# First layer of a two-layer transformer: low halves ahead of maxima, maxima within one step, banks dealt 3/2/3

### What is the reference?

```python
x = x + _layernorm(_L0_attn_ref(_layernorm(x), Wq, Wkv, Wo))
x = x + _layernorm(_L0_ffn_ref(_layernorm(x), q_scales, q_vals, bias))
x = x + _layernorm(_L1_attn_ref(_layernorm(x), ...))      # untouched
x = x + _layernorm(_L1_ffn_ref(_layernorm(x), ...))       # untouched

def _L0_attn_ref(hidden_states, Wq, Wkv, Wo):   # (4, 512, 512), 32 heads of 16, one key/value head
    q = (hidden_states @ Wq).reshape(b, s, NUM_HEADS, HEAD_DIM)
    kv = hidden_states @ Wkv
    k, v = (kv[..., :HEAD_DIM], kv[..., HEAD_DIM:])
    scores = jnp.einsum('bqhd,bkd->bhqk', q, k) * scale
    scores = jnp.where(causal, scores + slopes * (key position - query position), -jnp.inf)
    attn = jax.nn.softmax(scores, axis=-1)
    out = jnp.einsum('bhqk,bkd->bqhd', attn, v).reshape(b, s, h)
    return out @ Wo
```

### Which lines change?

Maxima: TensorE turns them before the later "others" of the step and before the fifth pieces, not after; ScalarE and VectorE split them in the same step and not in the next. VectorE does a pair's low weight halves ahead of the reductions and not behind them. SyncE issues the queries of a group one step later in its order, which puts them behind the maxima of the group before. Exponents have two banks, the rest three. Half of the 24 query transfers of group 0 are issued by ScalarE. The joining of the keys on VectorE moves to the end of its step.

```diff
-            fillings["rest"] += others(n)
+            fillings["rest"] += others(n)[:1]
             if n % GP == 0 and 0 <= n // GP - 1 < NG:
                 fillings["rest"].append(("m", n // GP - 1))
+            fillings["rest"] += others(n)[1:]
...
-        groups = {"s": banks[0:3], "x": banks[3:6], "rest": banks[6:8], "end": banks[0:6]}
+        groups = {"s": banks[0:3], "x": banks[3:5], "rest": banks[5:8], "end": banks[0:5]}
...
                     # SyncE, stack_queries
-                    for h in range(8):
+                    for h in range(8 if g else 4):
...
                     # SyncE, the steps
-                    g, r = divmod(n + 4, GP)
+                    g, r = divmod(n + (4 if n < 0 else 3), GP)
                     if r == 0 and 0 <= g < NG:
                         stack_queries(g)
...
                     # TensorE, the steps
+                    if n % GP == 0 and 0 <= n // GP - 1 < NG:
+                        turn_maxima(n // GP - 1)
                     for u in extra[1:]:
                         fill(u)
                     turn(n, 4)
-                    if n % GP == 0 and 0 <= n // GP - 1 < NG:
-                        turn_maxima(n // GP - 1)
...
                     # ScalarE
+                def stack_first_queries():
+
+                    act.wait_ge(s_qd, 1)
+                    act.wait_ge(s_st, 2)
+                    for h in range(4, 8):
+                        for lo, r in ((0, 16), (1, 32), (0, 48)):
+                            to = 64 * (h % 2) + r
+                            act.dma_start(qs[to:to + E0, 0, h // 2, :],
+                                          qq[lo][h * E0:(h + 1) * E0, 0, :]).then_inc(s_qs[0], 16)
...
-                        if i == 0 and (n - 1) % GP == 0 and 0 <= (n - 1) // GP - 1 < NG:
-                            maxima_hi((n - 1) // GP - 1)
                         if i == 2 and 0 <= n - V_LAG < NP:
                             copy_heads(n - V_LAG)
                         if i == 3:
                             for u in extra[:1]:
                                 evacuate(u)
+                        if i == 3 and n % GP == 0 and 0 <= n // GP - 1 < NG:
+                            maxima_hi(n // GP - 1)
...
+                    if n == -4:
+                        stack_first_queries()
...
                     # VectorE; join_keys(b) is the second part of stack_keys
+                    if 0 <= n - X_LAG - 1 < NP:
+                        weights_lo(n - X_LAG - 1, 0)
                     if 0 <= n < NP:
                         maximise(n, (0, 1))
                     if 0 <= n - X_LAG - 1 < NP:
-                        weights_lo(n - X_LAG - 1, 0)
-                    if (n - 1) % GP == 0 and 0 <= (n - 1) // GP - 1 < NG:
-                        maxima_lo((n - 1) // GP - 1)
+                        weights_lo(n - X_LAG - 1, 1)
                     if 0 <= n < NP:
                         maximise(n, (2, 3))
                     for u in extra[:1]:
                         evacuate(u)
-                    if 0 <= n - X_LAG - 1 < NP:
-                        weights_lo(n - X_LAG - 1, 1)
                     if 0 <= n < NP:
                         maximise(n, (4,))
+                    if n % GP == 0 and 0 <= n // GP - 1 < NG:
+                        maxima_lo(n // GP - 1)
...
+                    if at(n, FRONT["K"]) is not None:
+                        join_keys(at(n, FRONT["K"]))
```

More of the change, by code:

```diff
@@ L904, in stack_keys, with join_keys @@
                     dve.tensor_tensor(kk[1][:, :], bank_of(u)[:, :], kk[0][:, :], ALU.subtract).then_inc(s_kd, 1)
+                def join_keys(b):
                     if b >= 1:
```

### What did one profiled run look like?

How to read it: one execution, slowest core, us unless ns; L and a number is a source line. 1 busy time by engine, 2 the same in 40 slices (tenths; PEclk the granted TensorE clock), 3 DMA queues, 4 the chain that set the end, 5 groups by cost and what they waited for, 6 DMA issues and landing times. The chain is left out here.

```text
span 2355.3 us, 46322 instructions
## 1 busy us (share of the span) xinstructions
PE 2064.9 (88%) x17280; PEld 1235.7 (52%) x17280; DVE 1777.3 (75%) x3704; ACT 1393.8 (59%) x3030; POOL 961.6 (41%) x966
## 2 busy tenths in 40 slices
PE   7576787878765579999999999999999999988998
PEld 3254454545542245666666666666565656643443
DVE  5587888888855377787778787877787878877665
ACT  3354455554643377777768777777777777752222
POOL 1076667766883133323332333332333333343221
PEclk9789898989977789999999999999999999999999
DMA  6100010000101334543545444434444444430100
GB/s 229 39 14 28 15 48 12 31 28 14 39 2 45 109 75 68 95 86 68 95 86 96 82 72 95 86 68 94 84 95 72 85 81 87 86 94 19 36 19 36
DMA packets 394817, 153.70 MB, mean 65 GB/s; under 512 B 363153, under 2 KB 374033, under 8 KB 392545
## 3 DMA queue, kind: packets, MB, share of 16 engines
q1 hardware_dynamic: 394592, 150.73, 29.5%
HBM read 48.69 MB, written 11.53 MB: 26 GB/s over the span
## 5 line engine op out<-in xcount | busy, mean ns | idle before, releaser
L1633 POOL TENSOR_TENSOR q_in_sbuf<-q_in_sbuf,sinq 128x512 f32<-128x512 f32 x128 | 162.5, 1269 | 724.2 <-ACT q_in_sbuf L1765 603.1
L1777 ACT ACTIVATE xp<-xp,nm 128x128 f32<-128x128 f32 (+3 forms) x512 | 281.3, 550 | 200.4 <-DVE nm L1858 200.4
L793 ACT ACTIVATE weights<-bank,unit 128x512 f32<-128x512 f32 x320 | 210.6, 687 | 255.7 <-PE bank L596 254.4
L1742 ACT ACTIVATE probs_hi<-xp,rl 128x128 f16<-128x128 f32 (+3 forms) x512 | 245.2, 550 | 64.6 <-DVE rl L1878 64.6
L1829 DVE SCALAR_TENSOR_TENSOR probs_lo<-xp,rl,probs_hi 128x128 f16<-128x128 f32 (+3 forms) x512 | 282.3, 612 | 0.0
L517 POOL CAST weights_hi<-weights 128x1024 f16<-128x1024 f32 (+1 forms) x192 | 215.7, 1137 | 139.2 <-ACT weights L793 127.3
L1837 DVE TENSOR_TENSOR q1T_lo<-qf,q1T_hi 128x512 f16<-128x512 f32 x128 | 88.4, 690 | 226.6 <-ACT q1T_hi L1756 226.6
L1858 DVE CUSTOM_DVE_ANT_0 xp<-bank,mask,cs 128x128 f32<-128x128 f32 (+3 forms) x512 | 250.2, 544 | 0.0
L1659 PE MATMUL bank<-p1T_hi,v_hi 128*128 128x128 f16 x1280 | 222.3, 220 | 2.7 <-DMA p1T_lo<-probs_lo 2.6
L1659 PE MATMUL bank<-p1T_hi,v_lo 128*128 128x128 f16 x1280 | 222.2, 220 | 0.0
L1659 PE MATMUL bank<-p1T_lo,v_hi 128*128 128x128 f16 x1280 | 222.2, 220 | 0.0
(11 more groups left out here) (317 smaller groups left out, 5796.0 us busy)
## 6 DMA issues: line engine op xcount, KB each, us to landing
raw_q<-in_wq SPq DMA_DIRECT2D x8, 1024.0 KB, 6.2
raw_o<-in_wo SPq DMA_DIRECT2D x8, 1024.0 KB, 6.1
x_front<-in_x SPq DMA_DIRECT2D x4, 1024.0 KB, 7.0
q_stack<-q_hi SPq DMA_DIRECT2D x256, 16.0 KB, 1.8
xb<-in_x SPq DMA_DIRECT2D x4, 1024.0 KB, 5.5
wup<-in_wup SPq DMA_DIRECT2D x3, 1024.0 KB, 11.2
fused_scratch<-fused SPq DMA_DIRECT2D x12, 256.0 KB, 2.9
x_scratch<-xb SPq DMA_DIRECT2D x3, 1024.0 KB, 4.2
```

What stands on the lines that cost most here:

```text
L793: act.activation(px[:, p % 2, i, :], bank_of(("x", p, i))[:, :], ACT.Exp, scale=unit[:, 0:1]).then_inc(s_ed, 1)
L1633: pool.tensor_tensor(qs[:, i % 2, :], qs[:, i % 2, :], rope["sink" if u[0] == "k" else "sinq"][:, :], ALU.mult).then_inc(s_rot, 1)
L1742: ins = act.activation(pr[0][:, m % 2, c], xp[:, m % 3, c], ACT.Copy, scale=rl[:, m % 3, t:t + 1])
L1777: ins = act.activation(x, x, ACT.Exp, scale=-1.0, bias=nm[:, m % 3, t:t + 1], accum_out=ls[:, m % 3, t:t + 1])
```

### How long did it take before?

| | us |
|---|---|
| median of 3 runs | 2362.86 |
| range of the runs | 2359.07 to 2364.68 |
| profiled execution, its own time | 2357.08 |
| its span in the profile | 2355.3 |
| VectorE busy | 1777.3 (75%) |
| TensorE busy | 2064.9 (88%) |
| ScalarE busy | 1393.8 (59%) |
| GpSimd busy | 961.6 (41%) |

### What did the forecast say?

VectorE was taken as the nearer limit, with 106 us idle in the first layer's steps. Terms 8.6 + 17 + 3 + 4 - 4 = 29 us gave 2334 us, 8 times in 10 within 2312 to 2354.

### What happened to the run time?

Change in run time: -2.6%.

The changed kernel takes 2300.09 us (median; 2299.54 to 2300.99) against 2360.97 us for the kernel before (a fourth run joined the three of its table): 60.9 us less, a ratio of 0.9742 with a 95% interval of 0.9725 to 0.9759. The prediction was 2334 us, within 2312 to 2354. In the table, an exponent starts with TensorE's first product for it, L594 before and L595 after.

A forecast was written before the change was run, and what follows sets the result against it.

The forecast's parts named there:

- the wait for the maxima: TensorE's largest single stall, for the maxima in q_stack: 11 waits, 43.3 us, credited with 8.6 + 17 us.
- the nearer limit: First layer's steps, 118 to 690 us: VectorE busy 466 of 572 us, TensorE 428; 106 us of VectorE idle time.
- The mechanism of the maxima: Four maxima transfers stand behind 24 query transfers, 14.1 us; finished a step earlier and sent first, their waits should go.
- about three steps: Time left for the query transfers once the maxima go ahead of them; a step is 8.9 us.
- the credit of one half: Maxima waits behind the first, 34.7 us: 17 us credited, since VectorE's work keeps its length and fills part of the gap.
- The first wait: TensorE's first wait for the maxima in q_stack, in the ramp: counted whole, 8.6 us.
- the sum: Gains and charges over the kernel: 8.6 + 17 + 3 + 4 - 4 = 29 us.
- A third shared bank: Fills of a shared bank wait 4.0 us for the maxima to leave it; a third bank gives that back, +4.
- two exponent banks: Two exponent banks in place of three bind TensorE closer to ScalarE: a charge of 4 us.
- The forecast's way to a slower kernel: Late exponentials behind the normalisations stall TensorE 0.9 us in 64 steps, 58 against 33 us, about 2388 us; slower 0.08.
- two queues: First scores wait 14.6 us for queries; two queues halve issue time, but ScalarE's stack and key copies are held up: 3 us.

### Why the size was wrong: the wait for the maxima was credited at half

The main cause of the measured 60.9 us is that the maxima now arrive in q_stack before TensorE needs them. With only their old order put back (turned in one step, split in the next, sent behind the queries) the changed kernel took 2345.22 us, which is 45.1 us of the gain gone; with their new order alone in the kernel before it took 2324.59 us, 38.1 less.

**The bottleneck was named rightly.** VectorE was said to be the nearer limit, idle because TensorE does not fill its score banks. The traces fit it: from the first exponent to the last VectorE's busy time hardly moved (465.7 to 471.1 us) while its idle time fell from 105.8 to 52.3; it is now busy 90% of that stage and TensorE 80%; and TensorE's waits for the first of VectorE's reductions rose from 15.0 to 43.0 us.

**The mechanism of the maxima was right, but for a wait that it brought.** It was said that they leave late, behind 24 query transfers, that a step earlier and ahead of the queries they would be in time, and that the waits would go. They fell from 43.3 to 2.5 us, and the first maxima left at 107.3 us in place of 114.5. With the order of the transfers changed alone, the waits fell to 18.8 us and the time by 19.4, so the place in the queue was about half of this part's 38.1 us. It was also said that the queries would still have about three steps, with no term for their being late. Behind the first scores TensorE now waits 17.8 us for them, in place of 2.0.

**The step that failed is the credit of one half.** The first wait was counted whole at 8.6 us, and of the other 34.7 us only 17, on the argument that VectorE's reductions fill part of the gap. That makes 26 us; the maxima's part alone, their new order in the kernel before, measured 38.1. The first wait was sized well: with the part alone the first exponent came 8.8 us earlier. The miss lies behind it: the stage shortened by 30.4 us (571.5 to 541.1), where 17 were credited.

These waits cost more than half because VectorE runs dry in the long ones and stays so for a while after. One of them, in the kernel before:

```profile
218.65 0.61 PE L594 MATMUL bank<-q_stack,k_stack 128*128 128x512 f16 x1 [6.85 <-DMA q_stack<-m_lo]
...
219.94 0.69 DVE L950 TENSOR_REDUCE mx<-bank 128x1 f32<-128x512 f32 x1 [5.20 <-PE bank L584]
```

TensorE stood from 211.81 to 218.65 us. VectorE still had 2.9 us of work, then stood idle from 214.74 to 219.94, 1.3 us past the end of the wait. The time before, in and behind the wait by window (start and end, length, busy time of PE, PEld, VectorE, ScalarE and GpSimd, the granted clock, DMA share and GB/s):

```profile
205.00:211.81 6.81, 4.90 (x74) 3.30 (x74) 6.81 (x12) 4.03 (x8) 6.65 (x7) 1.00 0.09 25
211.81:218.65 6.84, 0.00 (x0) 0.00 (x1) 2.93 (x5) 0.00 (x0) 4.05 (x5) 0.79 0.07 19
218.65:220.00 1.35, 1.35 (x5) 0.64 (x6) 0.06 (x1) 0.54 (x1) 0.00 (x0) 0.50 0.06 12
```

TensorE came out of this wait at its lower clock, 0.50, in place of 1.00 ahead of it. Of the 55.8 us that VectorE stood idle ahead of its first four reductions, 28.7 begin in such a wait for the maxima or within 5 us behind it. Five waits of over 4 us, 30.9 us together, hold 26.2 of them; the six shorter ones, 12.4 us together, hold 2.5.

A nearer measure could be read before the change from VectorE's side, those 55.8 us. With the part alone they fell by 39.7, and the time by 38.1. It is a guide and no law: with the transfers reordered alone they fell by 16.9 us and the time by 19.4, with the low halves moved alone by 4.3 and 10.3, with the whole change by 47.1 and 60.9. It also tells two stalls of TensorE apart. Putting the low halves back brought 46.1 us of stalls in 45 short pieces ahead of the weighing of values and cost 10.1 us. Such a stall waits for VectorE's own low halves, so VectorE works through it: in the kernel before it was idle for 0.1 us of the 38.1 of these unnamed stalls in the stage. Putting the maxima back brought 67.2 us in 16 longer pieces and cost 45.1.

**A wait was also taken for a fixed amount.** With the other parts in place and the maxima late, the wait was 67.2 us and not 43.3, probably because the other stalls of TensorE had used up part of the delay. So the parts do not add up from the waits of the kernel before: on top of the others the maxima's part is worth 45.1 us, alone 38.1.

**The largest group of stalls was left out of the sum.** TensorE stood 63 us ahead of the weighing of values, mostly with no named releaser, and the sum had no term for the low halves at all. Putting VectorE's low halves back behind the reductions brought 46.1 us of stalls back and cost 10.1 us; moving them alone in the kernel before gained 10.3.

**The banks were mis-sized, both ways.** A third shared bank was put at +4 and two exponent banks at -4 us, nothing together. With the banks dealt 3/3/2 again (and the maxima split ahead of the fifth reduction) the kernel took 12.3 us more; what part of that is the bank's was not measured. The charge itself was far too low as a wait: TensorE's waits for ScalarE's exponentials rose to 28.8 us from 4.9 with three exponent banks. The forecast's way to a slower kernel was just this wait, at 0.9 us in each of 64 steps, 58 us; it came in 22 pieces of 1.3 us, and no run shows it to have lengthened the kernel by its sum.

**The first queries were judged nearly rightly.** A gain of 3 us was put down for two queues, since ScalarE's issues hold up its key copies. The scores start 2.0 us earlier (83.2 to 81.2); in every run with the second queue (and the later joining of the keys, which came with it) they start at 81.0 to 81.2 us, in every run without it at 82.9 to 83.2. What these 2 us are worth at the kernel's end was not measured. The first scores had waited 12.7 us for queries and not 14.6, which is the sum of two waits. ScalarE did nothing else for 8.6 us while it issued 12 transfers, the copy of the keys began at 76.8 us in place of 68.2, and TensorE then waited for the key stack and no longer for the queries. ScalarE's chain after the change shows it:

```profile
73.66 0.61 ACTq L740 DMA_DIRECT2D q_stack<-q_hi  x1
74.32 2.56 ACT L729 ACTIVATE q_stack<-position_rows,slope_rows 128x512 f16<-128x512 f16 x4 [8.58 <-issue]
76.78 0.57 ACT L767 ACTIVATE k_hi<-bank 128x512 f16<-128x512 f32 x1
```

The Trainium skill, "DMA: Bandwidth & Descriptors", section "Issuing engines are not separate DMA queues", says that starting transfers from several engines saves only the time that the sequencer takes to start them. The trace agrees: 24 issues of 0.59 us became two strings of 12, and the last one left at 73.96 us in place of 81.32.

The range was too narrow by the same steps: its low end of 2312 us allowed 51 us of gain, less than the 55.8 us that VectorE stood idle ahead of its first four reductions, and the sum had nothing for the stalls of the weighing.

What stays open: the mean granted clock in the stage, between its levels of 1.2 and 2.4 GHz (0.5 and 1), rose from 0.88 to 0.93 and TensorE's busy time fell by 11.3 us (428.1 to 416.8). It was 0.91 with the maxima's part alone and 0.89 with the maxima put back, so it rose as the long waits went; no run held one of the two still, so the clock's own share was not measured. Nor do the parts make a plain sum: taken away one at a time, the maxima, the low halves and the banks (with their moved split) cost 45.1, 10.1 and 12.3 us, 67.5 in all, more than the whole gain of 60.9.

### What carries over to other kernels?

Price a stall by the idle time that it hands to the limiting engine, not by its own length and not by a flat share: look at what that engine waits for, line by line. Here many short stalls that the limiting engine worked through were cheap (46.1 us cost 10.1); longer ones in which its inputs ran out were paid for the most part (67.2 us cost 45.1). And it can pay to order small, urgent transfers ahead of a long string of patient ones on the same queue: here it was worth 19.4 us for one changed number, although the string then came late in its turn (waits for queries 29.6 us in place of 14.6).

### What did the runs show that was not expected?

The low halves became slower with the whole change. These are VectorE's instructions for them, before and after (nanoseconds, least/median/most, then first and last start):

```profile
L964 DVE TENSOR_TENSOR weights_lo<-weights,weights_hi x128: 1205/1269/2234, 125.3 to 698.9; 128x1024 f16<-128x1024 f32 x128
```

```profile
L980 DVE TENSOR_TENSOR weights_lo<-weights,weights_hi x128: 1165/1645/2315, 114.3 to 639.1; 128x1024 f16<-128x1024 f32 x128
```

The median went from 1269 to 1645 ns and the sum from 188.4 to 197.5 us, which is more than the 5.4 us by which VectorE's busy time in the stage grew. Their new place alone does not do it: with them moved alone in the kernel before the median was 1368 ns, and in the changed kernel with the maxima put back 1277. A case in the kernel before shows what the long ones coincide with, a cast of GpSimd:

```profile
400.36 0.61 POOL L517 CAST weights_hi<-weights 128x512 f16<-128x512 f32 x1 [2.54 <-ACT weights L793]
...
403.14 1.04 POOL L517 CAST weights_hi<-weights 128x1024 f16<-128x1024 f32 x1
...
403.29 1.96 DVE L964 TENSOR_TENSOR weights_lo<-weights,weights_hi 128x1024 f16<-128x1024 f32 x1
...
406.14 1.04 POOL L517 CAST weights_hi<-weights 128x1024 f16<-128x1024 f32 x1 [1.96 <-ACT weights L793]
...
408.08 1.21 DVE L964 TENSOR_TENSOR weights_lo<-weights,weights_hi 128x1024 f16<-128x1024 f32 x1
...
408.59 1.17 POOL L517 CAST weights_hi<-weights 128x512 f16<-128x512 f32 x1 [1.41 <-ACT weights L793]
```

Started 0.15 us after a cast of 1.04 us, the subtraction took 1.96 us; begun with GpSimd at rest it took 1.21, and a smaller cast that GpSimd began 0.51 us into it took 1.17 us, where one like it took 0.61 at 400.36. The Trainium skill, "SBUF — State Buffer", section "SBUF: two separate sides", says that a VectorE operation with two SBUF inputs and a GpSimd operation that reads SBUF take a shared pair of ports in turn, one blocking the other for its whole length. These lines fit that; no run here was made to test it.
